# The neighbour sum of the last two graph layers: f32 weighted blocks replaced by sign masks and bf16 pieces

### Which function is being tuned?

```python
Wh = h @ W
e = (Wh @ a1)[:, None] + (Wh @ a2)[None, :]
e = leaky_relu(e, slope)
scores = where(adj > 0, e, -9e15)
attention = softmax(scores, axis=1)
h_prime = attention @ Wh
x = layernorm(x + elu(h_prime))
```

### Which lines change?

For the last two layers, exp(leaky_relu(s+d)) is split by the sign of s+d. ScalarE writes the sign of s+d as a byte for each edge (signs_act). An AND with the adjacency byte (0x38, the fp8 number 1.0, or 0) gives the mask of edges of positive sign, on VectorE; adjacency minus that mask gives the other, on GpSimd. Both are stationary on TensorE. The moving side has the values for either sign, each weighted and split in three bf16 pieces (3 x 65 = 195 columns). The three partial sums are added by a reduction on VectorE, and the sum for the lower sign is scaled by a factor of the row and added to the other. The rows' term s is spread over the partitions by transposes (spread_pe). Masks, pieces and sums lie in the room of the attention matrix of layer two. The recovery of adj moves from ScalarE to VectorE (show_dve). In the layer norm of the last three layers the mean is subtracted before the power is there. The calls are put in a written-out order for each engine (layers_act, layers_dve, layers_pe, and a list for GpSimd).

```diff
+    ONES8 = 0x38383838
+    MINUS8 = 0xB8B8B8B8 - 2 ** 32
+    PIECES = 3
+    HIGHEST = 1.1420073898156842e26
+    UNITS = NT
+    PAIRS = NT // 2
...
+        adj_words = adj[:, :, :, :].bitcast(I32)
+
+        def masks_in(region, dt):
+            flat = prob[:, region].rearrange("p t i -> p (t i)").bitcast(dt)
+            return flat.rearrange("p (g t i) -> p g t i", g=NG, t=NT)
+
+        def room(region, first, words):
+            return prob[:, region].rearrange("p t i -> p (t i)")[:, first:first + words]
+
+        signs = masks_in(1, I8)
+        mask = [masks_in(1, F8), masks_in(2, F8)]
+        mask_words = [masks_in(1, I32), masks_in(2, I32)]
+        PW = 2 * PIECES * FV
+        pieces = room(0, 0, NT * PW).bitcast(BF16).rearrange("p (l t m k f) -> p l t m k f", l=2, t=NT, m=2, k=PIECES)
+        scaled = room(0, NT * PW, 2 * GT * 2 * FV).rearrange("p (b t m f) -> p b t m f", b=2, t=GT, m=2)
+        sums = room(3, 0, 2 * GT * 2 * FV).rearrange("p (b t m f) -> p b t m f", b=2, t=GT, m=2)
...
+        def row_bank():
+            return psum[:, WH, :]
+
+        def pair_sums(n):
+            first = (2, 4, 0)[n % 3]
+            return psum[:, first:first + 2, :].rearrange("p t (m c) -> p t m c", m=2)[:, :, :, 0:PIECES * FV]
+
+        def unit(words, u):
+            half, jp = divmod(u, UNITS // 2)
+            return words[:, 2 * half:2 * half + 2, 2 * jp:2 * jp + 2, :]
 
...
+        def masks_pool(pool, al, first, end):
+
+            for u in range(first, end):
+                pool.wait_ge(mask0_ready, (al - 1) * UNITS + u + 1)
+                if al == 1:
+                    pool.wait_ge(va_done, 3 * NG + 3)
+                pool.tensor_tensor(unit(mask_words[1], u), unit(adj_words, u), unit(mask_words[0], u),
+                                   ALU.subtract).then_inc(mask1_ready, 1)
+
+        def last_piece(engine, al, g):
+
+            k = (al - 1) * NG + g
+            engine.wait_ge(piece1_ready, k + 1)
+            engine.tensor_tensor(pieces[:, al - 1, tiles(g), :, 2, :], scaled[:, g % 2],
+                                 pieces[:, al - 1, tiles(g), :, 1, :], ALU.subtract).then_inc(val_ready, 1)
+
...
+        def scales_act(act, al, g):
+
+            k = (al - 1) * NG + g
+            act.wait_ge(shift_ready, 3 + 4 * (NL - 1))
+            act.wait_ge(sd_ready, k + 1)
+            if k > 1:
+                act.wait_ge(val_ready, NG + k - 1)
+            else:
+                act.wait_ge(va_done, 3 * NG + 1)
+            d = sd[:, al - 1, tiles(g), 1]
+            act.activation(scaled[:, g % 2, :, 0, F], d, ACT.Exp, bias=shift[:, al, 3:4], scale=slopes[al])
+            act.activation(scaled[:, g % 2, :, 1, F], d, ACT.Exp, bias=shift[:, al, 4:5],
+                           scale=1.0).then_inc(weight_ready, 1)
+            act.activation(c0[:, al - 1, tiles(g)], sd[:, al - 1, tiles(g), 0], ACT.Exp, bias=shift[:, al, 2:3],
+                           scale=slopes[al] - 1.0).then_inc(c0_ready, 1)
+
+        def spread_act(act, al, g):
+
+            k = (al - 1) * NG + g
+            act.wait_ge(row_spread, k + 1)
+            act.activation(r_row[:, g, :], row_bank(), ACT.Copy).then_inc(row_ready, 1)
+
+        def signs_act(act, al, first, end):
+
+            for u in range(first, end):
+                half, jp = divmod(u, UNITS // 2)
+                gs = slice(2 * half, 2 * half + 2)
+                act.wait_ge(row_ready, (al - 1) * NG + 2 * half + 2)
+                if al == 1:
+                    act.wait_ge(va_done, 3 * NG + 2)
+                else:
+                    act.wait_ge(pair_done, PAIRS // 2 * (half + 1))
+                for jt in (2 * jp, 2 * jp + 1):
+                    act.wait_ge(sd_ready, (al - 1) * NG + jt // GT + 1)
+                    act.activation(signs[:, gs, jt, :], r_row[:, gs, :], ACT.Sign,
+                                   bias=sd[:, al - 1, jt, 1:2]).then_inc(signs_ready, 1)
+
+        def exp_act(act, al, g):
+
+            k = al * NG + g
+            act.wait_ge(h_ready, k + 1)
+            act.activation(e[:, k % 2], h[:, k % 2], ACT.Exp).then_inc(e_ready, 1)
+
+        def inputs_act(act, al, g):
             turned_act(act, turn_at(al, g), g)
-            weights_act(act, al, g)
-            row_act(act, al, g)
+            scales_act(act, al, g)
+
...
+        def show_dve(dve, g):
+
+            for c in range(4):
+                words = adj_words[:, g, 4 * c:4 * c + 4, :]
+                dve.tensor_scalar(words, words, MINUS8, ONES8, ALU.bitwise_xor, ALU.bitwise_and)
+
+        def sd_dve(dve, al, g):
+
+            dve.wait_ge(wh_done, al * NG + g + 1)
+            dve.tensor_copy(sd[:, al - 1, tiles(g), :], wh(MISC)[:, :, F:F + 2]).then_inc(sd_ready, 1)
+
+        def values_in_pieces(dve, al, g):
+
+            k = (al - 1) * NG + g
+            w = scaled[:, g % 2]
+            dve.wait_ge(weight_ready, al * NG + g + 1)
+            dve.tensor_tensor(w[:, :, :, 0:F], wh(MISC)[:, :, 0:F].unsqueeze(2).to_broadcast([PART, GT, 2, F]),
+                              w[:, :, :, F:FV].to_broadcast([PART, GT, 2, F]), ALU.mult).then_inc(scaled_ready, 1)
+            dve.wait_ge(scaled_ready, k + 1)
+            dve.tensor_copy(pieces[:, al - 1, tiles(g), :, 0, :], w).then_inc(piece0_ready, 1)
+            dve.wait_ge(piece0_ready, k + 1)
+            dve.tensor_tensor(w, w, pieces[:, al - 1, tiles(g), :, 0, :], ALU.subtract).then_inc(rest1_ready, 1)
+            dve.wait_ge(rest1_ready, k + 1)
+            dve.tensor_copy(pieces[:, al - 1, tiles(g), :, 1, :], w).then_inc(piece1_ready, 1)
+            if g == NG - 1:
+                last_piece(dve, al, g)
+
+        def masks_dve(dve, al, first, end):
+
+            for u in range(first, end):
+                dve.wait_ge(signs_ready, 2 * ((al - 1) * UNITS + u + 1))
+                dve.tensor_tensor(unit(mask_words[0], u), unit(mask_words[0], u), unit(adj_words, u),
+                                  ALU.bitwise_and).then_inc(mask0_ready, 1)
+
+        def pair_dve(dve, al, p):
+
+            n = (al - 1) * PAIRS + p
+            to = sums[:, p // 2 % 2, 2 * (p % 2):2 * (p % 2) + 2].rearrange("p t m f -> p (t m) f")
+            dve.wait_ge(pair_done, n + 1)
+            parts = pair_sums(n).rearrange("p t m c -> p (t m) c").rearrange("p a (k f) -> p a f k", k=PIECES)
+            dve.tensor_reduce(to, parts, AX_X, ALU.add).then_inc(pair_read, 1)
+
+        def rows_dve(dve, al, g):
+
+            k = (al - 1) * NG + g
+            b = (NG + k) % 2
+            low, high = sums[:, g % 2, :, 0, :], sums[:, g % 2, :, 1, :]
+            dve.wait_ge(pair_read, 2 * (k + 1))
+            dve.wait_ge(c0_ready, k + 1)
+            dve.scalar_tensor_tensor(out=low, in0=c0[:, al - 1, tiles(g)].unsqueeze(2).to_broadcast([PART, GT, FV]),
+                                     scalar=HIGHEST, in1=low, op0=ALU.min, op1=ALU.mult).then_inc(raised_ready, 1)
+            dve.wait_ge(raised_ready, k + 1)
+            dve.tensor_tensor(high, low, high, ALU.add).then_inc(total_ready, 1)
+            dve.wait_ge(total_ready, k + 1)
+            dve.reciprocal(rinv[:, tiles(g)], high[:, :, F]).then_inc(rinv_ready, 1)
+            dve.wait_ge(rinv_ready, NG + k + 1)
+            dve.tensor_tensor(h[:, b], high[:, :, 0:F], rinv[:, tiles(g)].unsqueeze(2).to_broadcast([PART, GT, F]),
+                              ALU.mult).then_inc(h_ready, 1)
+
+        def residual_dve(dve, al, g):
+
+            k = al * NG + g
+            dve.wait_ge(h_ready, k + 1)
+            dve.scalar_tensor_tensor(out=y[:, tiles(g), :], in0=h[:, k % 2], scalar=0.0, in1=x[:, tiles(g), :],
+                                     op0=ALU.max, op1=ALU.add).then_inc(y0_ready, 1)
+            dve.wait_ge(e_ready, k + 1)
+            dve.wait_ge(y0_ready, k + 1)
+            dve.scalar_tensor_tensor(out=y[:, tiles(g), :], in0=e[:, k % 2], scalar=1.0, in1=y[:, tiles(g), :],
+                                     op0=ALU.min, op1=ALU.add).then_inc(y_ready, 1)
+            layer_norm_dve(dve, LAYER[al], g, 0)
+            layer_norm_dve(dve, LAYER[al], g, 1)
+
...
+        def spread_pe(pe, al, g):
+
+            k = (al - 1) * NG + g
+            pe.wait_ge(sd_ready, k + 1)
+            for q in range(GT):
+                last = pe.transpose(row_bank()[:, q * PART:(q + 1) * PART],
+                                    sd[:, al - 1, g * GT + q, 0:1].to_broadcast([PART, PART]), ident[:, :])
+            last.then_inc(row_spread, 1)
+
+        def unit_pe(pe, al, pairs, jp):
+
+            for m, ready in ((0, mask0_ready), (1, mask1_ready)):
+                for p in pairs:
+                    n = (al - 1) * PAIRS + p
+                    g, half = p // 2, p // 4
+                    if jp == 0 and m == 0 and n > 2:
+                        pe.wait_ge(pair_read, n - 2)
+                    if al == 1 and p == 2 and jp == 0 and m == 0:
+                        pe.wait_ge(va_read, 4 * NG)
```

(245 more changed lines are left out.)

127 lines of the change are left out of this document (63 added, 64 removed).

### What does the profiler show before the change?

How to read it: one execution, slowest core, us unless ns; L and a number is a source line. 1 busy time by engine, 2 the same in 40 slices (tenths; PEclk the granted TensorE clock), 3 DMA queues, 4 the chain that set the end, 5 groups by cost and what they waited for, 6 DMA issues and landing times.

```text
span 420.6 us, 7514 instructions
## 1 busy us (share of the span) xinstructions
PE 399.3 (95%) x3043; PEld 231.8 (55%) x3043; DVE 295.0 (70%) x705; ACT 189.6 (45%) x219; POOL 66.1 (16%) x104
## 2 busy tenths in 40 slices
PE   8999999999988999989999999999999999899991
PEld 6723343344335677769999999883343333333330
DVE  2297899947799999982231314665988796699993
ACT  3092745878978988899920001221203213211001
POOL 8000266753000000000000001111011010110111
PEclk9659999999999999999999999999999999999997
DMA  8999100000000000000000000000000000000000
GB/s 126 107 108 107 13 0 2 2 0 2 0 1 2 2 2 2 2 2 2 3 2 3 2 3 2 2 2 0 0 2 0 0 2 0 0 1 12 14 4 21
DMA packets 3137, 5.82 MB, mean 14 GB/s; under 512 B 352, under 2 KB 928, under 8 KB 3104
## 3 DMA queue, kind: packets, MB, share of 16 engines
q0 software_dynamic: 2304, 4.20, 10.0%
q1 hardware_dynamic: 800, 1.15, 0.8%
HBM read 17.41 MB, written 0.52 MB: 43 GB/s over the span
## 4 chain that ended last, share of the span: by engine, by line
issue 72%; PE 21%; POOL 4%; ACT 1%; DVE 1%; POOLq 0%; DVEq 0%
PE psum L987 14%; POOL rstd L337 2%; PE psum L944 2%; POOL v L335 2%; PE psum L933 1%; PE psum L923 1%; ACT prob L422 1%; PE psum L1175 1%; PE psum L952 1%; DVE x L644 0%; POOL h_scaled L278 0%; PE psum L971 0%; PE psum L1183 0%; PE psum L1020 0%; DVE w_src L885 0%
## 5 line engine op out<-in xcount | busy, mean ns | idle before, releaser
L987 PE MATMUL psum<-prob,val 128*65 128x512 f32 x384 | 172.5, 601 | 0.4 <-DVE prob L589 0.4
L589 DVE SCALAR_TENSOR_TENSOR prob<-r_row,b_col,adj 128x512 f32<-128x512 f32 x192 | 135.0, 748 | 0.0
L987 PEld LDWEIGHTS psum<-prob,val 128*65 128x65 f32 x384 | 51.4, 139 | 105.4 <-issue 78.0
L1155 PEld LDWEIGHTS psum<-val,prob 128*128 128x128 f16 x1536 | 86.3, 97 | 3.5 <-issue 2.3
L1155 PE MATMUL psum<-val,prob 128*128 128x128 f16 x1536 | 87.2, 218 | 1.0 <-DVE e L728 1.0
L343 ACT ACTIVATE xT<-psum 64x512 f32<-64x512 f32 x16 | 9.1, 589 | 103.5 <-PE psum L923 103.5
L335 POOL TENSOR_TENSOR v<-mv,powers 128x4 f32<-128x4 f32 x12 | 6.5, 546 | 294.6 <-DVE mv L626 294.6
L1166 PE MATMUL psum<-adj,hide 128*128 128x512 fp8e4 x128 | 48.6, 379 | 3.7 <-ACT r_row L427 1.1
L1167 PE MATMUL psum<-r_row 72*128 72x512 bf16 (+1 forms) x128 | 48.6, 380 | 0.0
L730 DVE TENSOR_REDUCE e<-psum 128x256 f32<-128x512 f32 x12 | 8.3, 691 | 47.2 <-PE psum L1155 47.2
L1092 PEld LDWEIGHTS psum<-val,prob 128*128 128x128 f16 x512 | 30.9, 97 | 8.4 <-DVE prob L841 2.0
(11 more groups left out here) (119 smaller groups left out, 349.1 us busy)
## 6 DMA issues: line engine op xcount, KB each, us to landing
adj<-adj_t POOLq DMA_DIRECT2D x16, 256.0 KB, 20.4
x<-x_rows SPq DMA_DIRECT2D x1, 512.0 KB, 3.5
out_rows<-x SPq DMA_DIRECT2D x4, 128.0 KB, 1.7
wts<-weights SPq DMA_DIRECT2D x1, 101.5 KB, 4.7
```

The costliest lines, as they stand in the source:

```text
L589: dve.scalar_tensor_tensor(out=prob[:, g, jt, :], in0=r_row[:, g, :], scalar=b_col[:, al % 2, jt:jt + 1], in1=adj[:, g, jt, :], op0=ALU.ma ...
L987: last = pe.matmul(psum[0:FV, k % 2, :], val[:, SLOT[al], jt, :], prob[:, g, jt, :], start=(jt == 0), stop=(jt == NT - 1))
L1155: last = pe.matmul(product_sums(k, q), prob16[:, g, jt, a, q * PART:(q + 1) * PART], val16[:, (n + 1) % 2, jt, 0:HALF], start=(q == 0 and ...
```

### How long did it take before?

| what | us |
|---|---|
| median of 3 runs | 424.25 (424.09 to 424.81) |
| the profiled execution, its own time | 422.5 |
| its span | 420.6 |
| PE busy in the span | 399.3 (95%) |
| DVE busy | 295.0 (70%) |
| ACT busy | 189.6 (45%) |
| POOL busy | 66.1 (16%) |

### What was predicted before the run?

TensorE, busy 49.58 of 50 us where the change acts, was taken to bound the kernel. From 424.25 us, 30 saved on TensorE and 4.5 of waits added gave 398.75, said as 398 us, range 386 to 411.

### What happened to the run time?

Run time went up by 6.4%.

The kernel became slower: 450.38 us in the median of 4 runs (449.13 to 455.08) against 424.17 us for the kernel before, a ratio of 1.064 (95% interval 1.056 to 1.073). The profiled execution took 455.08 us, the slowest of the four, with a span of 453.3 us; that of before had 420.6 us. The other three executions took 449.13 to 451.3 us at a mean granted clock of 0.925 to 0.929, so some 5 us of what the trace shows, and some of its low clock, belong to that execution and not to the kernel's median.

What follows compares the result with a forecast made beforehand.

Steps and rivals of the forecast that it cites:

- TensorE's work falls from 115 us to 83 to 89 us.: Neighbour sums of two layers: 256 f32 instructions give way to 2 x 512 masked matmuls; TensorE saves 26 to 32 us.
- ScalarE's Signs cost 66 us, VectorE 80 to 90 us, GpSimd under 2.5 us a unit.: Mask work moved off TensorE: 64 Signs, VectorE's masks, sums and pieces, and some 2.5 us available for each of GpSimd's 32 units.
- TensorE waits 3 to 6 us together, at the start of the first layer and when the last group passes through normalisation at the next.: Starts of the two changed layers: masks need the previous layer's second product group and spread rows; 3 to 6 us together.
- three engines lie within 15% of TensorE: Changed layers: estimated total busy times of ScalarE, VectorE and GpSimd, compared with TensorE's 83 to 89 us.
- A clock of 1.00.: New matmuls of the two changed layers: priced at 81 to 87 ns each, with no term for a lower clock.
- The tail stays about 10 us.: End of the kernel: the tail of about 10 us stays, a microsecond shorter or longer.
- The way in which it would end slower.: Changed layers: masks set the pace, through Sign-to-Exp turns or GpSimd over 4 us a unit; near 435 us, slower 0.05.

### Why was the prediction wrong?

The prediction said 398 us, from 386 to 411, and faster with 0.93; measured were 450.4 us. Point by point:

- *TensorE's work falls from 115 us to 83 to 89 us.* The price at full clock was right: the new matmuls cost 87 ns, 89 us for 1024, where the old sums took 115 us. With the Signs, ANDs and subtractions left out they took 92.4 us, and the whole kernel 404.7 us. That lies inside the forecast range, but it is a kernel without the mask work. In the changed kernel itself they took 111.5 us.
- *ScalarE's Signs cost 66 us, VectorE 80 to 90 us, GpSimd under 2.5 us a unit.* Right in size for two of the three: 68.2 us of Signs at 1135 ns, GpSimd 1.3 us for each subtraction; VectorE was busy 97.7 us from 278 us on, 8 us over. No time was lost between Sign and exponential: after an exponential at 314.05 us of 0.42 us the next Sign ran from 314.37 us.
- *TensorE waits 3 to 6 us together, at the start of the first layer and when the last group passes through normalisation at the next.* This is the step that failed. The idle time ahead of the new matmuls was 41.4 us, 25.9 of it for ANDs and 13.6 for partial sums. The start of the first of the two layers took 6.5 us of it, up to 302 us. The last layer took another 15.5 us, 3.5 to 4.7 us in each of four laps between 371 and 402 us; 3.5 us more lay at 346 us; and VectorE read a partial sum late three times, for 3.4 to 4.4 us each. The forecast counted no wait for partial sums. The step compared totals of busy time for each engine ("three engines lie within 15% of TensorE") and took them to overlap. Here they did not, for each engine's list has to let them. ScalarE had a copy or an exponential that depends on TensorE's next step ahead of Signs whose inputs were long there, and TensorE had its next unit behind those Signs. Each lap then cost the sum of the engines' times, 8.2 us, and not the largest.
- *A clock of 1.00.* This failed with it. The sum priced every new matmul at full clock, as the kernel before had it in this stage, without saying so. In the laps the granted clock was 0.62 from 371 to 407 us, a mix of the two levels, 2.4 and 1.2 GHz: a unit of 24 matmuls took 4.1 us at 0.50 where it takes 2.2 at 1.00. The units at 0.50 to 0.59 came after waits of 3.5 to 4.7 us. Over the stage that is an estimated 20 us of the 111.5 us of matmul time; this is of the slowest of four executions, and the others had a mean clock of 0.925 to 0.929 instead of 0.911. The Trainium skill describes this on the page "TensorE: Matmul & The Clock Gate", in the section on how the clock oscillates in real kernels: a wait between each two short stretches of work makes every stretch start cold, so that the cost is paid again at each. This trace agrees for the four laps from 371 to 402 us: 3.6 to 4.1 us a unit against 2.2.
- *The tail stays about 10 us.* Right: TensorE ends at 443.2 us and the span at 453.3 us.
- *The way in which it would end slower.* The forecast named masks that set the pace, because Sign and exponential alternate at a price or GpSimd takes over 4 us a unit. Masks did set the pace in the waits, but by neither: by their place in the lists. It also priced this end at 435 us, where 450.4 was measured.

The main cause of the measured outcome is the written order of the engines' lists, with the clock behind it. With the same instructions in another order on ScalarE, VectorE and GpSimd alone, the kernel took 429.3 us (ratio to before 1.016 instead of 1.064); with TensorE's list and three reductions moved too, 417.1 us (ratio 0.987, 0.983 to 0.991), 33 us less than as it was written and 1.3% less than the kernel before. Its idle time ahead of the new matmuls was 16.5 us instead of 41.4, its matmuls took 95.7 us instead of 111.5. That is 33 of the 52 us by which the forecast was too low; the other 19 were not parted, and no order that was tried came within the forecast range of 386 to 411 us. Moving the three late reductions alone gave 446.3 us, and filling the waits with small matmuls to hold the clock 448.2 us: neither brought back more than a small part by itself.

### What carries over to other kernels?

When work moves from one bound engine to three others, don't stop at comparing their totals; walk one lap through the lists and ask of each instruction whether something ahead of it in its own list waits for the engine that waits for it. In this kernel it paid to put an instruction whose inputs are there ahead of one that still waits for the engine to be fed, and, with the other moves, a read that frees a bank ahead of work that nobody waits for. When long dense blocks become short units with waits between them, price the units at the lower clock as well: here 4.1 us instead of 2.2.

### What did the runs show of the hardware?

VectorE slowed beside GpSimd. The multiply that ends a layer norm, 128x256 f32 with both inputs in SBUF, took 0.43 us when GpSimd was idle and 1.42 us when GpSimd's subtraction had begun just ahead of it. The timeline of the kernel after:

```profile
319.21 1.25 POOL L369 TENSOR_TENSOR prob<-adj,prob 128x512 int32<-128x512 int32 x1
319.32 1.42 DVE L812 TENSOR_TENSOR x<-y,rstd 128x256 f32<-128x256 f32 x1 [0.35 <-POOL rstd L361]
...
444.30 0.43 DVE L812 TENSOR_TENSOR x<-y,rstd 128x256 f32<-128x256 f32 x1 [0.95 <-POOL rstd L361]
```

It ended 0.28 us after GpSimd's operation did, as if it had first waited for it. The Trainium skill says so on the page "SBUF — State Buffer", in the section on the two separate sides: VectorE with two SBUF inputs and a GpSimd operation that reads SBUF exclude each other for a whole instruction. The eight multiplies after 285 us averaged 922 ns; an engine that helps with masks thus takes time from the one that it relieves.

A cast from f32 to bf16, which has one input, was held up in the same way: 1.00 us beside GpSimd's subtraction and 0.43 us alone, and it too ended 0.29 us after the subtraction. Same trace:

```profile
302.05 1.27 POOL L369 TENSOR_TENSOR prob<-adj,prob 128x512 int32<-128x512 int32 x1 [10.34 <-DVE prob L1065]
302.61 1.00 DVE L1053 CAST prob<-prob 128x520 bf16<-128x520 f32 x1
...
398.54 0.43 DVE L1053 CAST prob<-prob 128x520 bf16<-128x520 f32 x1
```

The weight load of a 128x128 byte mask was hidden behind the 195 columns. In the kernel without masks the loads took 87.3 us for 1024, 85 ns each, beside 92.4 us of matmuls.
